# The last batch of an eight-batch graph kernel: final steps moved into the unit tables, and a new order of its tail

## What was changed

The final steps of the last batch leave `FINAL_AT` and stand in the last batch's tables as `f_...`, in a half of a unit as all other steps do. Batch 6's steps stand at other units: `x2t0` of TensorE goes from the first half of unit 13 to the second of 15, `f_rd0` from behind unit 20 to unit 18, on GpSimd ahead of `ln3_norm`. The order of banks is worked out for the final steps too. The last batch gets its own lists of which evacuations ScalarE and VectorE take (`LO_LAST`, `HI_LAST`) and of paired score units. The tail's order of each engine is a list. The counts of the two final norms are apart, so that pieces of the second and third norm may change places, and the last values product signals each of its two tiles. The arithmetic is the same.

```diff
 BESIDE_LAST = {
-    4: (["rt0"], ["rt1"]), 6: ([], ["wo0"]), 7: (["wo1"], []),
-    13: (["x2t0"], ["x2t1"]), 14: ([], ["w10", "w11", "w12", "w13"]), 17: (["w20"], ["w21"]),
+    6: (["rt0"], []), 7: (["rt1"], []), 9: (["wo0", "wo1"], []), 15: ([], ["x2t0"]),
+    16: (["x2t1", "w10", "w11", "w12", "w13"], ["w20"]), 18: (["w21", "f_rd0"], []), 22: ([], ["f_wo0"]),
+    28: (["f_x2t0"], ["f_rd1"]), 29: ([], ["f_wo1", "f_w1a0"]), 31: (["f_w1b0"], []),
 }
 ASIDE_LAST = {
-    2: ([], ["x1b"]), 3: (["rden"], []), 4: (["rt0"], ["rt1"]), 6: ([], ["wo0"]), 7: (["wo1"], []),
-    9: (["ln2_stats0"], ["ln2_stats1"]), 10: (["ln2_norm"], []), 13: (["x2t0"], ["x2t1"]),
-    14: ([], ["w10", "w11", "w12", "w13"]), 17: (["w20"], ["w21"]), 18: ([], ["ln3_stats0"]),
-    19: ([], ["ln3_stats1"]), 20: (["ln3_norm"], []),
+    4: ([], ["rden"]), 5: ([], ["x1b"]), 6: ([], ["rt0"]), 7: ([], ["rt1"]),
+    9: (["wo0", "wo1", "ln2_stats0", "ln2_stats1"], ["f_bo0", "ln2_norm"]), 15: ([], ["x2t0"]),
+    16: (["x2t1", "w10", "w11", "w12", "w13"], []), 17: (["w20"], []), 18: ([], ["f_rd0", "w21", "ln3_stats0"]),
+    19: (["ln3_stats1"], ["ln3_norm"]), 21: ([], ["f_on0"]), 24: ([], ["f_wo0"]), 25: (["f_ln2_0"], []),
+    26: ([], ["f_ap2_0"]), 28: (["f_x2t0"], ["f_rd1"]), 29: (["f_on1"], ["f_wo1", "f_w1a0", "f_ln2_1"]),
+    31: (["f_w1b0"], []),
 }
 ON_O = ('ag1', 'g1', 'h1t1', 'k0', 'v0', 'v1', 'w10', 'w12', 'wo1', 'x1t0', 'x1t1')
 AV_AT = (10, 12)
 LO_BY_SCALAR = (4, 5, 6, 7, 9, 10, 11, 13, 14, 16, 17, 18, 20, 22, 25, 28, 29, 30, 31)
 HI_BY_VECTOR = (1, 10, 12, 15, 17, 23, 24, 29)
 PAIRED = (0, 2, 4, 10, 12, 13)
+LO_LAST = (0, 1, 2, 4, 5, 6, 7, 8, 9, 11, 13, 14, 15, 16, 17, 18, 20, 21, 22, 23, 24, 25, 26, 28, 30)
+HI_LAST = (0, 3, 9, 13, 15, 17, 19, 21, 25, 29)
+PAIRED_LAST = (0, 2, 4, 5, 13)
 COPY_AT = 12
 POST_KINDS = {"rt": 2, "wo": 2, "x2t": 2, "w1": 4, "w2": 2}
 PREP_KINDS = {"h1t": 2, "g": 2, "ag": 2, "x1t": 2, "q": 2, "k": 2, "v": 2}
@@ -149,19 +155,25 @@
 NV = 5 + 2 + HC + 9
 
 FINAL_PIECES = ((0, 4), (4, 2), (6, 2))
-FINAL_AT = {7: ["bo0"], 20: ["rd0"], 21: ["on0"], 22: ["wo0"], 23: ["ln2_0"], 25: ["ap2_0"], 26: ["x2t0"], 27: ["w1a0"],
-            28: ["w1b0"], 29: ["rd1", "on1"], 30: ["wo1"], 31: ["ln2_1"]}
-FINAL_BANK = {"rd0": 7, "wo0": 7, "x2t0": 7, "w1a0": 7, "w1b0": 7, "w20": 3, "rd1": 7, "wo1": 7, "x2t1": 1, "w11": 7,
-              "w21": 1, "rd2": 0, "wo2": 2, "x2t2": 0, "w12": 2, "w22": 7}
+FINAL_BANK = {"rd0": 7, "wo0": 7, "x2t0": 7, "w1a0": 7, "w1b0": 7, "w20": 7, "rd1": 7, "wo1": 7, "x2t1": 1, "w11": 1,
+              "w21": 4, "rd2": 3, "wo2": 2, "x2t2": 5, "w12": 1, "w22": 3}
+TAIL_PE = ("T30", "f_x2t1", "f_rd2", "T31", "f_w11", "V1", "f_wo2", "f_w20", "f_w21", "f_x2t2", "f_w12", "f_w22")
+TAIL_ACT = ("E31", "L30", "L31", "H30", "f_x2t1", "H31", "f_rd2", "f_w11", "f_gelu0", "f_x2t2", "f_w12")
+TAIL_DVE = ("f_ap2_1", "f_rd2", "L30", "L31", "f_on2", "H30", "f_wo2", "f_ln2_2", "f_w20", "f_ap2_2", "f_ln3_0",
+            "f_w21", "f_ap3_0", "f_w22", "H31", "f_ln3_1", "f_ln3_2", "f_ap3_1", "f_ap3_2")
+TAIL_POOL = ("f_rd2", "f_ap2_1", "f_ln2_2", "f_ln3_0", "f_ap2_2", "f_ln3_1", "f_ln3_2")
...
+        def final_freed(s):
+
+            kind, p = s[2:-1], int(s[-1])
+            if kind == "rd":
+                return (e_on, p + 1) if FINAL_PIECES[p][0] < T - QT else (e_rdc, p - 1)
+            if kind in ("w1a", "w1b"):
+                return e_hid, "ab".index(kind[-1]) + 1
+            if kind == "w1":
+                return (e_hid, HC * (p + 1)) if p < 2 else (e_gelu, 1 + HC * (p - 1))
+            return {"wo": e_sum, "x2t": e_x2tc, "w2": e_s3}[kind], p + 1
+
         def bank_order():
 
             last, before = {}, {}
+
+            def take(name, bank, freed_by):
+
+                if name not in before:
+                    before[name] = last.get(bank)
+                    last[bank] = freed_by
+
+            def take_final(s):
+
+                bank = FINAL_BANK[s[2:]]
+                if bank < BANK_T:
+                    last.setdefault(bank, (low_done, B * UNITS))
+                if BANK_T <= bank < BANK_O:
+                    last.setdefault(bank, ((ptlo_done, pthi_done)[bank - BANK_T], B * UNITS))
+                take(s, bank, final_freed(s))
...
-                                before["O", g] = last.get(BANK_O)
-                                last[BANK_O] = (oT_done, g + 1)
+                                take(("O", g), BANK_O, (oT_done, g + 1))
+                            if bt == END and u == UNITS - 1:
+                                take(("O", B * (T // QT) - 1), BANK_O, (e_on, len(FINAL_PIECES)))
                         for s in table[u][half]:
+                            if s.startswith("f_"):
+                                take_final(s)
+                                continue
                             if s not in BANKED and s not in CONV:
                                 continue
                             n = bt + 1 if s in PREP2 or s in CONV else bt - 1
                             name = s[:3] + "a" if s in CONV else s
                             whole = s[:3] if s in CONV else s
-                            if (name, n) not in before:
-                                before[name, n] = last.get(number(whole))
-                                last[number(whole)] = P2.freed(whole, n) if s in PREP2 else freed(whole, n)
-            before["end"] = last[BANK_AUX]
+                            take((name, n), number(whole), P2.freed(whole, n) if s in PREP2 else freed(whole, n))
+            for s in TAIL_PE:
+                if s.startswith("f_"):
+                    take_final(s)
             return before
...
-        def by_scalar(n, u):
-
-            return u in LO_BY_SCALAR and not (isinstance(n, int) and n == B - 1 and u >= UNITS - 4)
+        def low_by_scalar(n, u):
+
+            return u in (LO_LAST if n == END else LO_BY_SCALAR)
+
+        def high_by_scalar(n, u):
+
+            return u not in (HI_LAST if n == END else HI_BY_VECTOR)
...
+                if s == "ln3_":
+                    final_pow(len(FINAL_PIECES) + p)
...
             batches(pool, body)
-            final_step("ap2_", 1)
-            final_step("rd", 2)
-            final_pow(2)
-            final_pow(3)
-            final_step("ap2_", 2)
-            final_pow(4)
-            final_pow(5)
+            for s in TAIL_POOL:
+                final_step(s[2:-1], int(s[-1]))
...
-                if s == "on" and p < 2:
+                if s == "on" and t0 < T - QT:
                     dve.wait_ge(e_rdT, p + 1)
                     dve.wait_ge(oT_done, END * (T // QT) + (t0 + nt) // QT)
                     nc.vector.tensor_tensor(fT7[:, cols], final_bank("rd", p), oT[:, cols], ALU.mult).then_inc(e_on, 1)
-                if s == "on" and p == 2:
-                    dve.wait_ge(e_rdc, 1)
-                    dve.wait_ge(av_done, B * (T // QT))
-                    nc.vector.tensor_tensor(fT7[:, cols], obank, oT[:, cols], ALU.mult).then_inc(e_on, 1)
+                if s == "on" and t0 >= T - QT:
+                    dve.wait_ge(e_rdc, p - 1)
+                    dve.wait_ge(e_tile, t0 + nt - (T - QT))
+                    nc.vector.tensor_tensor(fT7[:, cols], obank[:, P * (t0 - T + QT):P * (t0 + nt - T + QT)], oT[:, cols], ALU.mult)\
+                        .then_inc(e_on, 1)
...
-                    paired = u // 2 in PAIRED
+                    paired = u // 2 in (PAIRED_LAST if bt == END else PAIRED)
...
             batches(dve, body)
-            evac_lo(END, UNITS - 2)
-            if UNITS - 2 in HI_BY_VECTOR:
-                evac_hi(END, UNITS - 2)
-            final_step("ap2_", 1)
-            final_step("rd", 2)
-            evac_lo(END, UNITS - 1)
-            if UNITS - 1 in HI_BY_VECTOR:
-                evac_hi(END, UNITS - 1)
-            final_step("on", 2)
-            final_step("wo", 2)
-            final_step("ln2_", 2)
-            final_step("w2", 0)
-            final_step("ln3_", 0)
-            final_step("ap2_", 2)
-            final_step("w2", 1)
-            final_step("ln3_", 1)
-            final_step("ap3_", 0)
-            final_step("w2", 2)
-            final_step("ln3_", 2)
-            final_step("ap3_", 1)
-            final_step("ap3_", 2)
+            for s in TAIL_DVE:
+                if s[0] == "L":
+                    if not low_by_scalar(END, int(s[1:])):
+                        evac_lo(END, int(s[1:]))
+                elif s[0] == "H":
+                    if not high_by_scalar(END, int(s[1:])):
+                        evac_hi(END, int(s[1:]))
+                else:
+                    final_step(s[2:-1], int(s[-1]))
...
-                    pe.wait_ge(oT_done, END * (T // QT) + q)
+                    pe.wait_ge(*before["O", B * (T // QT) - 1])
                 for j in range(T):
                     for h in range(H):
                         ins = nc.tensor.matmul(banks[HD * h:HD * (h + 1), BANK_O, P * i:P * (i + 1)],
```

(139 more changed lines are left out.)

37 lines of the change are left out of this document (15 added, 22 removed).

## What the kernel has to compute

```python
q = (x1 @ Wq).reshape(B, N, H, hd).transpose(0, 2, 1, 3)      # H = 4, hd = 32, N = 1024
k = (x1 @ Wk).reshape(B, N, H, hd).transpose(0, 2, 1, 3)
v = (x1 @ Wv).reshape(B, N, H, hd).transpose(0, 2, 1, 3)
scores = jnp.einsum('bhnd,bhmd->bhnm', q, k) / np.sqrt(hd).astype(np.float32)
scores = jnp.where(adjacency[None, None] > 0, scores, jnp.float32(-1000000000.0))
attn = jax.nn.softmax(scores, axis=-1)
o = jnp.einsum('bhnm,bhmd->bhnd', attn, v)
o = o.transpose(0, 2, 1, 3).reshape(B, N, D)
o = o @ Wo + bo
x2 = _layernorm(x1 + o, g2, be2)
m = jax.nn.gelu(x2 @ W1 + b1, approximate=False) @ W2 + b2
return _layernorm(x2 + m, g3, be3)
# x = x + this, for every batch
```

## The kernel as it stood

| | |
|---|---|
| time, median of 3 runs | 1243.63 us (1242.17 to 1244.23) |
| the profiled execution | 1245.2 us, span 1243.4 us |
| PE busy over the span | 1137.4 us (91%) |
| DVE, ACT, POOL busy | 65%, 64%, 43% |
| PE busy, last six fortieths of the span | 9, 9, 7, 6, 8, 5 tenths |
| PE busy in 1160 to 1180 us | 9.06 of 20 us |
| longest waits of PE after 1090 us | 10.9 us and 4.7 us, both for POOL |

### One profiled run, no edit

One profiled execution on the slowest core, in us unless ns is written; L12 is line 12 of the kernel. 1 busy time (PEld: TensorE's weight loads), 2 busy tenths in 40 slices (PEclk: granted clock), 3 DMA queues, 4 the chain that ended last, 5 costly groups with the idle time before them and its releaser, 6 DMA issues.

```text
span 1243.4 us, 25633 instructions
## 1 busy us (share of the span) xinstructions
PE 1137.4 (91%) x10166; PEld 754.3 (61%) x10166; DVE 813.4 (65%) x1709; ACT 789.8 (64%) x1436; POOL 535.7 (43%) x835
## 2 busy tenths in 40 slices
PE   5699999999997689999999999999999999997685
PEld 3355665566665366576676576677667667654454
DVE  4876777677674347766756765675685676675374
ACT  3355554555441377867877877887795796877462
POOL 3433333333441124255555556547437627534401
PEclk9799999999999699999999999999999999999797
DMA  7001011101100200201200300400400210120100
GB/s 211 1 18 35 1 35 34 35 1 36 34 18 1 76 2 19 60 2 35 77 2 20 93 1 2 111 2 2 111 2 2 77 36 2 45 68 1 34 1 17
DMA packets 64213, 42.26 MB, mean 34 GB/s; under 512 B 2272, under 2 KB 61024, under 8 KB 64096
## 3 DMA queue, kind: packets, MB, share of 16 engines
q1 hardware_dynamic: 64096, 40.64, 11.7%
HBM read 21.76 MB, written 12.58 MB: 28 GB/s over the span
## 4 chain that ended last, share of the span: by engine, by line
PE 49%; ACT 9%; POOL 3%; DVE 3%; issue 1%; DMA 1%; SPq 0%; ACTq 0%; DVEq 0%; POOLq 0%
PE banks L1944 14%; PE banks L1933 9%; PE banks L1960 8%; PE banks L444 6%; ACT prob L1595 4%; PE banks L436 2%; PE banks L472 2%; PE banks L1917 2%; DVE prob L1744 1%; PE banks L429 1%; ACT pt L1605 1%; PE banks L1909 1%; ACT pt L1616 1%; PE banks L1901 1%; POOL post L293 1%
## 5 line engine op out<-in xcount | busy, mean ns | idle before, releaser
L1744 DVE CUSTOM_DVE_ANT_0 prob<-banks,off 128x1024 f32<-128x1024 f32 x256 | 306.8, 1219 | 134.0 <-PE banks L1933 133.6
L1595 ACT ACTIVATE prob<-prob,ntop 128x1024 f32<-128x1024 f32 x256 | 295.4, 1154 | 19.4 <-DVE ntop L1744 18.5
L1944 PEld LDWEIGHTS banks<-ident,prob 128*128 128x128 f32 x2048 | 227.6, 142 | 118.8 <-issue 63.0
L1944 PE MATMUL banks<-ident,prob 128*128 128x128 f32 x2048 | 276.2, 278 | 16.3 <-ACT pt L1605 13.3
L1933 PE MATMUL banks<-qk 32*128 32x512 f32 x512 | 147.7, 653 | 11.5 <-DMA kswap<-qk 6.4
L1933 PE MATMUL banks<-kswap,qswap 32*128 32x512 f32 x512 | 147.7, 653 | 0.0
L1605 ACT ACTIVATE pt<-banks 128x512 f32<-128x512 f32 x148 | 88.4, 597 | 92.9 <-PE banks L1944 92.4
L757 POOL TENSOR_SCALAR z<-z 128x1024 bf16<-128x1024 bf16 x64 | 67.1, 1048 | 153.2 <-DVE z L941 152.9
L1139 PE MATMUL banks<-hT 128*128 128x512 f32 x256 | 126.3, 617 | 5.2 <-ACT prob L832 3.7
L1616 ACT ACTIVATE pt<-banks 128x512 f32<-128x512 f32 x192 | 115.2, 600 | 24.6 <-PE banks L1944 24.6
L832 ACT ACTIVATE prob<-banks,nmax 128x1024 f32<-128x1024 f32 x64 | 71.2, 1113 | 90.0 <-DVE nmax L953 89.6
(11 more groups left out here) (201 smaller groups left out, 1772.9 us busy)
## 6 DMA issues: line engine op xcount, KB each, us to landing
xin<-in_x SPq DMA_DIRECT2D x8, 512.0 KB, 5.1
pt<-in_adj SPq DMA_DIRECT2D x8, 512.0 KB, 10.3
after_block<-xn SPq DMA_DIRECT2D x8, 512.0 KB, 3.5
h1x<-after_block SPq DMA_DIRECT2D x8, 512.0 KB, 4.5
x_of_two_batches<-h1x SPq DMA_DIRECT2D x8, 512.0 KB, 3.2
qswap<-qk SPq DMA_DIRECT2D x16, 256.0 KB, 3.8
hid<-x_of_two_batches SPq DMA_DIRECT2D x7, 512.0 KB, 5.4
hid<-after_block SPq DMA_DIRECT2D x7, 512.0 KB, 4.0
```

The lines of the kernel that those rows point to most:

```text
L1595: nc.scalar.activation(prob[:, u % SLOTS, :], prob[:, u % SLOTS, :], ACT.Exp, bias=ntop[:, u:u + 1], scale=-1.0, accum_out=den[:, par, u:u ...
L1744: nc.vector.tensor_tensor_reduce(prob[:, u % SLOTS, :], scores[u % 2], off[:, u // H, :], 1.0, 3.0e38, ALU.add, ALU.min, ntop[:, u:u + 1]) ...
L1944: ins = nc.tensor.transpose(banks[:, BANK_T + half, P * q:P * (q + 1)], prob[:, u % SLOTS, P * t:P * (t + 1)], ident[:, :])
```

## Measured

The kernel now needs 2.4% less time.

The changed kernel takes 1213.81 us (median of 4 runs, 1213.34 to 1214.29) against 1243.04 us for the kernel before on the same chip. The ratio is 0.9764, with a 95% interval of 0.9747 to 0.9781: 29 us less. The forecast was 1226 us, 1218 to 1235.

A forecast was written before the change was run, and what follows sets the result against it. The prediction took TensorE as the bound engine, standing twice behind GpSimd in the last batch. Its terms, 15.6 + 3 + 3 - 4 = 17.6 us less, gave 1226 us, with 1218 to 1235 us for 8 cases in 10.

The forecast's parts named there:

- The step that named these waits: Last batch: TensorE stands behind GpSimd for 4.67 us (second norm) and 10.94 us (rd0), both on the path to the end.
- 15.6 us for the two waits: Last batch, TensorE behind GpSimd: removing the waits of 4.67 and 10.94 us saves 15.6 us.
- 3 us for work at the lower clock behind them: TensorE behind both waits: 0.8 us for eight transposes, about four times as much work in all, 3 us saved.
- 3 us for the tail: Tail: table load and GELU run during the last values product, last second-norm piece applied earlier, 3 us saved.
- 4 us given back: Units 28 to 31 have more bank 7 steps and evacuation waits; VectorE may stand in unit 26; 4 us lost.
- VectorE meeting the third norm on GpSimd: Unit 26: VectorE may stand at f_ap2_0 because the third norm starts later relative to the units; part of 4 us lost.
- more steps in the units 28 to 31: Bank 7 goes through more steps there, with a wait for an evacuation at each; part of 4 us lost.
- The strongest rival: Third norm delays f_ln2_0 and f_ap2_0 about 10.94 us; units 28-31 and tail lose about 10; about 1246 us; slower: 0.04.

## Looking back

### Why the prediction named the right causes and missed the size

**The main cause.** The last batch was held up by TensorE standing still behind GpSimd twice, for 10.94 us before the first transposes of the final output projection and for 4.67 us before the transposes of the second norm. GpSimd was running the long chain of batch 6's norms each time, and its own short step for the output projection stood behind the third norm. The change removes both waits: it puts that step ahead of the norm, and takes the transposes of the second norm two and a half units later. Putting only the first back makes the changed kernel 10.5 us slower (1224.34 against 1213.81 us), with a wait of 12.1 us in its trace; putting only the second back makes it 4.9 us slower, with a wait of 4.8 us. Moving the first step alone in the kernel before gains 10.0 us (ratio 0.9914). The step that named these waits, and held that they lie on the path to the end, was right. Measured from the start of the last batch's first score block to that of its last, the first is worth 11.4 us and the second 5.4 us, 16.8 us of the 31.9 us by which the last batch got shorter in the profiled executions, the tail included. "The units" below is this stretch, from the first score block to the last.

**Which steps failed.** The sum was 17.6 us: 15.6 us for the two waits, 3 us for work at the lower clock behind them and 3 us for the tail, less 4 us given back. The measured gain is 29.2 us. The waits and the path were right; terms of the sum were missing or too small. The redrawn evacuation lists had no term and are worth 3.9 us of the units; with them the units 28 to 31, which the prediction took as a loss, got shorter. The tail's 3 us measured 5.0 us for its order and banks alone, and 6.9 us in all. In the profiled executions the units got 25.0 us shorter, where the sum had 14.6: 16.8 us are the two waits, 3.9 us the lists, and the other 4.3 us are steps that moved and were not put back, and what the parts do together.

**The clock behind the waits, and what came back.** The prediction added 3 us for work at the lower clock and took off 4 us for two things: VectorE meeting the third norm on GpSimd, and more steps in the units 28 to 31. Neither size holds by itself, but for the waits the two nearly cancel, and they do so in the runs. With the first wait put back, the next score block behind it started 12.5 us later than in the changed kernel, for a wait of 12.1 us, and 1.1 us of this came back by the last unit. With the first step alone moved in the kernel before, that score block started 12.8 us earlier, for a wait of 10.94 us, and 2.7 us came back. With the second wait put back the units took 5.4 us more, for a wait of 4.8 us. Together the two waits, 12.1 + 4.8 us long, are worth 16.8 us. The part for the units 28 to 31 was wrong: from the score block of unit 28 to that of unit 31 it took 9.4 us before, 9.6 us in the changed kernel with the old lists, and 8.7 us in the changed kernel.

The granted clock in the kernel before was 0.51, which is the lower of TensorE's two levels (1.2 GHz), for most of the long wait and for 5 us of work behind it. Of the kernel before:

```profile
1169.00:1178.00 9.00, 0.00 (x1) 0.03 (x1) 0.00 (x0) 0.00 (x0) 8.68 (x11) 0.51 0.00 0
1178.00:1183.00 5.00, 5.00 (x22) 3.17 (x23) 1.41 (x3) 1.72 (x3) 0.00 (x0) 0.51 0.34 105
```

The Trainium skill says in "TensorE: Matmul & The Clock Gate", section "Loop structure matters more than you think", that a long wait for a DMA in front of matmuls leaves them at the lower clock, and that evacuations beside them do not. The waits here are for GpSimd and not for a DMA, and the traces show the same of them: eight transposes took 1.91 us behind the waits of 12.1 and 4.8 us, and 1.09 us elsewhere. A shorter wait did not always do this, as the tail below shows. The traces agree on the second in that the changed kernel's stretch from 1160 to 1180 us ran at 1.00 with VectorE and ScalarE evacuating all through.

**What the sum left out: the redrawn lists.** The prediction had no term for the lists that say which engine evacuates which bank. With the lists and pairs of the other batches put back, the kernel took 1216.38 us, 2.6 us more, and the units 3.9 us more. TensorE then waits 2.78 us for an evacuation that stands on VectorE behind the statistics of the output projection. Put back together with the two waits and the tail, the units lose another 1.8 us beyond the single losses. Leaving the lists out took for granted that, where TensorE is the bound engine, who evacuates doesn't matter. But in a fixed order of steps an evacuation behind a long step on the other engine is a wait of TensorE.

**The tail was worth more than the term it got.** The prediction counted 3 us for letting the GELU and its table load run during the last values product, and for taking the last piece's second norm earlier. From the start of the last score block to the end, the tail got 6.9 us shorter (33.4 to 26.6 us). To the start of the MLP's output products it took 15.6 us before and 10.5 us after; with only the old order and banks of the tail put back it took 13.5 us. So 2.9 us of this come from the order, as counted. What the term missed is behind that point: from the output products to the end it took 17.8 us before, 18.1 us with the old order put back, and 16.0 us with the new one. With the old order put back, the first 24 output matmuls took 4.55 us against 2.92 us, and the wait for VectorE behind them was 1.87 us against 1.15 us. In all, the old order and banks alone made the tail 5.0 us longer.

How much of this is the clock is not shown. In the kernel before, the last values product ran at a granted clock of 0.57 (1217 to 1221 us) and took 3.41 us, where 1.95 us is its length at the full clock, and the 24 output matmuls behind the GELU's wait of 3.3 us ran at 1.00 and took 2.94 us. With the first step alone moved in that kernel it was the other way round, 1.95 us for the product and 4.34 us for the 24 matmuls behind the same wait, and the tail was 33.2 us against 33.4. And with only the second wait put back in the changed kernel, the last 8 output matmuls took 2.05 us against 1.13, while the tail was 0.1 us longer.

**The other side did not happen.** The strongest rival was that the third norm would hold up the second-norm step of the final pieces by about 11 us. In the changed kernel the norm's last addition ends at 1171.3 us, and what it holds up is one small operation of VectorE, for 1.5 us.

**What stays open.** With all four parts put back (the two waits, the lists, the tail) the kernel took 1241.5 us, a ratio of 0.9979 to the kernel before (0.9968 to 0.9989), so 26.7 of 29.3 us are accounted for. The remainder, 2.6 us by the ratios and 4.4 us by the stretches of single executions, is with steps that were not put back. The kernel with all four put back is 2.0 us ahead of the kernel before at unit 6, where batch 6's first output steps stand two units later than before, 0.7 us ahead at unit 22, behind the long wait, and 2.6 us ahead at the last unit; its tail is 1.7 us shorter. Which of the moved steps does this was not tried. Also open is why the four parts together cost more than one by one: 2 us more by the stretches, 6 us by the medians.

### What to carry to other kernels

When every engine takes its steps in a fixed order, look at the bound engine's list of waits before its busy share. A single step that stands behind a long, unrelated chain on an engine 43% busy cost 10 us here, and it needed no more than to stand two units earlier, ahead of that chain. A wait that was removed was worth about its length here (16.8 us for 12.1 and 4.8): the slower work behind it and what the other engines take back nearly cancelled. Where a row ran at the lower clock, as the last values product did, don't count its extra time as a gain unless something removes it: with the first step alone moved it fell on the next products instead. Then redraw who evacuates what, because the steps that moved leave their evacuations behind the wrong neighbours.

### What the runs showed of the hardware that was not expected

A VectorE operation on 128x4 elements took 0.17 us when GpSimd was idle and up to 2.16 us when it met a GpSimd addition of 128x1024 elements. In the changed kernel:

```profile
1168.90 2.37 POOL L1570 TENSOR_TENSOR post<-post,hid 128x1024 f32<-128x1024 f32 x1
...
1169.68 1.63 DVE L1817 TENSOR_SCALAR ve_ln<-mv_ln 128x4 f32<-128x4 f32 x1
```

It ends within 0.1 us of the addition (1171.31 and 1171.27 us), and so it did in the changed kernel with the old evacuation lists (1.35 us) and in the kernel before with GpSimd's short step alone moved ahead of the norm (2.16 us). Where the operation came after the norm, as in the kernel before and in the changed kernel with that step put back behind the norm, it took 0.17 us. The Trainium skill says in "SBUF — State Buffer", section "SBUF: two separate sides", that GpSimd shares one pair of ports with VectorE's operations in a two-port mode or with two inputs in SBUF, as an exclusive lock that whichever starts first holds for the whole instruction. The rows fit that, though none shows in which mode this operation ran. An evacuation of VectorE and its score blocks beside the same norm kept their usual lengths (0.69 and 1.22 us).
